# VectorE copies the last quarter of the turned queries, and GpSimd makes the low half of the next context ahead of the mask rows

## Chip, cores and metric

One Trainium2 chip; the program runs on all 8 of its cores, each with 8 of the 64 batch entries. The metric is the device time of the slowest core in microseconds (us).

## The reference

Per entry: 256 rows of 256 values (`x`), 120 context rows, 16 heads of width 16. Cut to what matters:

```
n   = layernorm(x)
q   = n @ Wq + bq ; k, v = ctx @ Wk + bk, ctx @ Wv + bv
att = where(causal & mask, q k^T / 4, -1e9) ; y = softmax(att) v
x   = x + tanh(g_x) * (y @ Wo + bo)
p   = softmax(layernorm(x) @ w_router)          # 16 experts, the best 2 of each row
x   = x + tanh(g_f) * sum over the 2 of  p * proj(silu(gate(.)) * fc(.))   # 32 places an expert
```

## The kernel before

Every engine has a program of its own, run in order; semaphores (the `Steps` objects) order the engines among each other. The eight entries of a core go through a loop `step(b)`, b from 0 to 7, which exists once for each engine. Step b runs attention for entry b, prepares entry b+1 (turned inputs, keys, values, queries), finishes entry b-1, and on VectorE and GpSimd begins entry b+2. Behind the loop come two groups of four entries through the experts, then the output rows are gathered and added. There is no planner: the order within a step is written out by hand.

Products that need more than one pass of precision are split in a high and a low half. For the context, ScalarE copies the high half (`split_context`, L495, its last work for entry b+2 in step b), and GpSimd subtracts it from the original (`low_context`, L367, the end of its step b). TensorE's `project_kv(b+1)` (L1166 to L1171) in the next step needs this, and the low half of the turned inputs by VectorE (`low_inputs`, L760, from a bank that ScalarE has copied at L499). `mask_rows` (L352 and L354, three operations) writes the mask of entry b+2, which is read two steps later.

The queries of entry b+1 are turned at the end of step b: `turn_q(b+1, t)` for the row half t = 0, 1, in two banks a and b each (L1204). ScalarE copies all four quarters to `qT` (L545): qT0a, qT0b, qT1a, qT1b. TensorE's `maxima` of units 0 to 3 read t = 0, those of units 4 to 7 t = 1. VectorE reduces each unit's bank (`maxima`, L754).

VectorE's step b ends with `turn_k(b+1)` (L811, L812), in step 4 the router's logits, then `norm_in(b+2)` (L722), and in step 5 `choose_first(0)` (L852 to L862), in step 6 `choose_second(0)` (L866 to L880). These choose the two experts of each row for the first four entries. TensorE's `rank(0)` (L1336) in step 7 stands between maxima(0, 1) and `heads_turned(6)` and waits for the second choice (`oh`, L879). ScalarE's `exponentials(0)` stands at the end of its step 5, and waits for L855.

Ahead of the loop, VectorE does `turn_k(0)`, `moments_in(1)` (L712), `norm_in(1)` (L722); GpSimd computes the scale between the last two (L360, L362).

Of the kernel before, what the change touches and what calls it, by code (L numbers as in the profile page):

```python
# [34 lines left out]
P = 128  # L35
# [17 lines left out]
LAST = B - 1  # L53
# [18 lines left out]
def build(nc, x, ctx_in, mask, g_x, g_f, Wk, bk, Wq, bq, Wv, bv, Wo, bo, w_r, w_fc, w_gate, w_proj,  # L72
          c_ident, c_upper, c_causal, c_iota, c_first, c_shift, out):
    st = ExitStack()
    with st:
# [6 lines left out]
        def steps(name, names):  # L82
            return Steps(sem(name), names.split())
# [138 lines left out]
        dve_n = steps("dve_n", "stats aggr")  # L222
        dve_a = steps("dve_a", "xn xl kf klo qf qhi1 qlo0 qlo1")
        dve_k = steps("dve_k", "kTb")
        dve_v = steps("dve_v", "v")
        gps_l = steps("gps_l", "cl")
        act_l = steps("act_l", "cT")
        act_a = steps("act_a", "xnT khi qhi0 kTa qT0a qT0b qT1a qT1b")
        pe_a = steps("pe_a", "xnT kv q kTa kTb qT0a qT0b qT1a qT1b")
        pe_b = steps("pe_b", " ".join(f"max{u}" for u in range(8)) + " shT0 shT1")  # L230
        dve_b = steps("dve_b", " ".join(f"max{u}" for u in range(8)))
# [100 lines left out]
        def _(gp):  # L332
# [77 lines left out]
            def step(b):  # L410
                prev, nxt, nxt2 = b >= 1, b + 1 < B, b + 2 < B
                if nxt2 and b != 1:
                    allowed(b + 2)
                if prev:
                    scale_out(b - 1)
                if nxt2 and b == 1:
                    allowed(b + 2)
                if nxt2:
                    scale_in(b + 2)
                    gp.wait_ge(dve_a.sem, dve_a.upto("xn", b + 2))  # L420
                if nxt:
                    with_bias(b + 1)
                if 2 <= b < GB + 2:
                    low_half(b - 2)
                if nxt2:
                    mask_rows(b + 2)
                    low_context(b + 2)

            nc.gpsimd.memset(ones[:, :], 1.0).then_inc(gps_c.sem, 1)
            nc.gpsimd.memset(power[:, :], -0.5)  # L430
# [41 lines left out]
        def _(act):  # L472
# [67 lines left out]
                nc.scalar.copy(kbd[QK:P, 1:8:2, 0:S2], blk[QK:P]).then_inc(act_a.sem, 1)  # L540

            def turn_q(b, t):
                for f in range(2):
                    act.wait_ge(pe_a.sem, pe_a.upto(f"qT{t}{'ab'[f]}", b))
                    nc.scalar.copy(qT[:, 4 * f:4 * f + 4, t * P:(t + 1) * P],  # L545
                                   ps["in"][f][:, :].rearrange("p (g t) -> p g t", g=4)).then_inc(act_a.sem, 1)
# [159 lines left out]
        def _(dve):  # L706
# [101 lines left out]
            def turn_k(b):  # L808
# [2 lines left out]
                V.tensor_copy(kbd[0:QK, 8:16:2, 0:S2], blk[0:QK])  # L811
                V.tensor_copy(kbd[QK:P, 9:16:2, 0:S2], blk[QK:P]).then_inc(dve_k.sem, 1)  # L812

            def heads_normed(b):

                yh = [bank[:, :].rearrange("p (h d) -> p h d", h=H) for bank in ps["out"]]
                for t in range(TT):
                    dve.wait_ge(pe_d.sem, pe_d.upto(f"yn{t}", b))
                    V.reciprocal(rden[:, t, :], yh[t][:, :, HD]).then_inc(dve_d.sem, 1)
                for t in range(TT):  # L820
                    dve.wait_ge(dve_d.sem, dve_d.upto(f"rd{t}", b))
                    V.tensor_tensor(heads(y[:, t, :]), yh[t][:, :, 0:HD],
                                    rden[:, t, :].unsqueeze(2).broadcast_to([P, H, HD]), ALU.mult).then_inc(dve_d.sem, 1)
# [187 lines left out]
            def step(b):  # L1011
                prev, cur, nxt, nxt2 = b >= 1, b < B, b + 1 < B, b + 2 < B
                if cur:
                    maxima(b, (0, 1))
                if nxt:
                    low_inputs(b + 1)
                if b == 0:
                    bias_v(0)
                    gated_bias()
                if cur:  # L1020
                    maxima(b, (2, 3))
                if b == 0:
                    rows(1)
                if prev:
                    heads_normed(b - 1)
                if nxt:
                    bias_k(b + 1)
                    bias_v(b + 1)
                if cur:
                    maxima(b, (4, 5))  # L1030
                    maxima(b, (6, 7))
                if nxt:
                    split_k(b + 1)
                if prev and cur:
                    residual(b - 1)
                if nxt:
                    bias_q(b + 1)
                if nxt2:
                    rows(b + 2)
                if prev and cur:  # L1040
                    norm_again(b - 1)
                if nxt:
                    split_q(b + 1)
                if nxt2:
                    moments_in(b + 2)
                if b == LAST:
                    positions(0)
                    for e in range(2):
                        dispatch(0, e)
                if nxt:  # L1050
                    turn_k(b + 1)
                if b == GB:
                    logits(0)
                if nxt2:
                    norm_in(b + 2)
                if b == 0:
                    tables()
                if b == GB + 1:
                    choose_first(0)
                if b == GB + 2:  # L1060
                    choose_second(0)
# [11 lines left out]
            split_q(0)  # L1073
            dve.wait_ge(gps_c.sem, gps_c.upto("zeros"))
            turn_k(0)
            moments_in(1)
            norm_in(1)
            for b in range(B):
# [53 lines left out]
        def _(pe):  # L1132
# [75 lines left out]
            def maxima(b, units):  # L1208

                s = b % 2  # L1210
                pe.wait_ge(gps_r.sem, gps_r.upto("maskneg", b))
                pe.wait_ge(dve_k.sem, dve_k.upto("kTb", b))
                for u in units:
                    t, quad = divmod(u, 4)
                    bank = score_banks[u % 4]
                    if quad == 0:
                        pe.wait_ge(act_a.sem, act_a.upto(f"qT{t}b", b))
                    if masked(b, u):
                        pe.wait_ge(act_f.sem, act_f.upto(f"mask{u}", b - 1))
                    elif u >= 4:  # L1220
                        pe.wait_ge(dve_b.sem, dve_b.upto(f"max{u - 4}", b))
                    elif u < 2:
                        pe.wait_ge(act_a.sem, act_a.upto("kTa", b))
                    elif b >= 1:
                        pe.wait_ge(act_s.sem, act_s.upto(f"e{u + 4}", b - 1))
                    if not masked(b, u):
                        mm(bank[:, 0:4 * SP2].rearrange("p (h k) -> p h k", h=4), bigident[:, :],
                           maskneg[:, s, t, :].unsqueeze(1).broadcast_to([P, 4, SP2]), start=True, stop=False)
                    for p in range(2):
                        g = 2 * quad + p  # L1230
                        ins = mm(bank[:, p * 2 * SP2:(p + 1) * 2 * SP2], qT[:, g, t * P:(t + 1) * P],  # L1231
                                 kbd[:, HP * g:HP * (g + 1), :].rearrange("p h k -> p (h k)"), start=False, stop=p == 1,
                                 skip_group_check=masked(b, u))
                    ins.then_inc(pe_b.sem, 1)
# [89 lines left out]
            def rank(g):  # L1324

                pe.wait_ge(dve_t.sem, dve_t.upto("oh2", g))
                if g == 0:
                    pe.wait_ge(act_a.sem, act_a.upto("qT1b", LAST))
                else:
                    pe.wait_ge(dve_m.sem, dve_m.upto("hid4", g - 1))  # L1330
                for t in range(TT):
                    for k in range(K):
                        dst = rank_bank[g][:, (t * K + k) * GB * E:(t * K + k + 1) * GB * E]
                        upto = [(upper, t, k)] + [(ones, v, k) for v in range(t)] + [(ones, v, 0) for v in range(TT) if k]
                        for n, (tri, v, c) in enumerate(upto):
                            ins = mm(dst, tri[:, :], oh[:, v, c].rearrange("p b e -> p (b e)"), start=n == 0,  # L1336
                                     stop=n == len(upto) - 1)
                ins.then_inc(pe_t.sem, 1)

            def dispatch(g, b):  # L1340

                pe.wait_ge(gps_h.sem, gps_h.upto("xl", g * GB + b))
                for t in range(TT):
                    pe.wait_ge(dve_p.sem, dve_p.upto(f"disp{b}{t}", g))
                    for c in range(CC):
                        if t == 0:
# [1 line left out]
                            if b >= 2:  # L1348
                                pe.wait_ge(act_m.sem, act_m.upto(f"xe{b - 2}{c}", g))
                            elif g == 0 and b == 0:  # L1350
                                pe.wait_ge(act_a.sem, act_a.upto(f"qT1{'ab'[c]}", LAST))
                                pe.wait_ge(act_d.sem, act_d.upto("x2T", LAST - 1))
                            elif g == 0:
                                pe.wait_ge(act_s.sem, act_s.upto(f"e{6 + c}", LAST))
                            elif b == 0:
                                pe.wait_ge(dve_m.sem, dve_m.upto(f"hid{E // 2 - 2 + c}", g - 1))
                            elif c == 0:
                                pe.wait_ge(act_m.sem, act_m.upto(f"xe{GB - 1}0", g - 1))
                            else:
                                pe.wait_ge(dve_m.sem, dve_m.upto(f"xe{GB - 1}1", g - 1))  # L1360
# [208 lines left out]
```

## Time and profile before

| | us |
|---|---|
| median of 3 runs | 265.76 (264.5 to 269.08) |
| the profiled execution | 263.29 |
| its span, slowest core (core 2) | 261.5 |
| spans of the eight cores | 255.7 to 261.5 |
| TensorE matmul busy | 235.2 (90%) |
| VectorE busy | 193.8 (74%) |
| ScalarE busy | 144.6 (55%) |
| GpSimd busy | 95.5 (37%) |

The profile is of one execution. The span runs from the first to the last instruction of a core. Matmuls overlap, their ends are modelled, and so a row's start is surer than its end. In the timelines below a row with x2 or x8 holds that many instructions, and what stands in brackets is the idle time of the engine ahead of it with what ended it. The loop of attention takes the time up to about 172 us.

### The profile page before, as it was taken

To read this page: it belongs to the slowest core of one execution; us is meant where nothing else is said; L and a number is where in the kernel's file an instruction comes from. 1 tells how busy PE (TensorE), PEld (TensorE's weight loads), DVE (VectorE), ACT (ScalarE), POOL (GpSimd) and SP (SyncE) were. 2 spreads that over 40 slices of the span, in tenths; PEclk is the share of its full clock that TensorE was granted. 3 is DMA by queue.
4 is the path that set the end of the run, shared out by engine and by line. 5 is a ranking of instruction groups with operands and counts; after the bars stand their busy time and mean duration, and the time that the engine had idled before them with its cause. 6 is when DMAs were issued, how large, how long until landed. Compare 5 with 4: busy or idle time off the path is not lost. (4 is left out here: it accounts for less than half of the span.)

```text
span 261.5 us, 5302 instructions; the slowest of 8 cores (255.7 to 261.5 us)
## 1 busy us (share of the span) xinstructions
PE 235.2 (90%) x2018; PEld 194.1 (74%) x2018; DVE 193.8 (74%) x471; ACT 144.6 (55%) x291; POOL 95.5 (37%) x143
## 2 busy tenths in 40 slices
PE   8777699999998998999998997999999898998793
PEld 2555578968977978968977976778988466994682
DVE  1287678887977978967999898355678894663965
ACT  2363297597597597587596595374234442234510
POOL 5266435125237146127135200100133085575320
PEclk9999999999999999999999999799999999999999
DMA  6891357623523723002000000000000471324435
GB/s 127 132 187 45 56 153 152 174 84 64 147 97 64 176 68 67 0 3 64 0 4 0 3 0 3 0 0 3 0 3 1 132 193 43 120 80 111 152 103 201
DMA packets 24824, 19.65 MB, mean 75 GB/s; under 512 B 4192, under 2 KB 24032, under 8 KB 24800
## 3 DMA queue, kind: packets, MB, share of 16 engines
q1 hardware_dynamic: 18896, 13.42, 20.2%
q10 hardware_dynamic: 4944, 3.28, 6.2%
q0 software_dynamic: 960, 2.62, 3.9%
q8 instruction: 16, 0.26, 0.4%
q14 instruction: 8, 0.07, 0.1%
HBM read 14.60 MB, written 4.72 MB: 74 GB/s over the span
## 5 line engine op out<-in xcount | busy, mean ns | idle before, releaser
L381 POOL TENSOR_TENSOR veps<-mv,epst 128x2 f32<-128x2 f32 x8 | 1.6, 197 | 68.2 <-DVE mv L717 68.2
L754 DVE TENSOR_REDUCE shiftq<-ps_score 128x4 fp32r<-128x480 f32 x32 | 19.5, 650 | 6.9 <-PE ps_score L1231 6.8
L532 ACT ACTIVATE work<-ps_score 120x512 f32<-120x512 f32 x32 | 17.6, 612 | 6.6 <-PE ps_score L1258 6.6
L754 DVE TENSOR_REDUCE shiftq<-ps_max 128x4 fp32r<-128x480 f32 x32 | 19.5, 651 | 1.1 <-PE ps_max L1231 1.1
L1409 PE MATMUL ps_out<-wp,hid 128*32 128x256 f32 x256 | 16.3, 383 | 2.9 <-DVE kcat L979 1.5
L1204 PEld LDWEIGHTS ps_in<-ident_r,qcat 128*128 128x128 f32 x128 | 12.1, 140 | 7.9 <-DVE qcat L804 3.6
L1257 PE MATMUL ps_score<-qT,kbd 128*120 128x256 f32 x64 | 16.4, 288 | 1.8 <-ACT shiftT L518 1.8
L545 ACT CAST qT<-ps_in 128x512 fp32r<-128x512 f32 x32 | 17.4, 605 | 0.9 <-PE ps_in L1204 0.9
L532 ACT ACTIVATE work<-ps_max 120x512 f32<-120x512 f32 x32 | 17.7, 627 | 0.0
L1294 PE MATMUL ps_out<-back_rows,turn_rows 128*128 128x256 f32 x64 | 16.8, 410 | 0.2 <-ACT turn_rows L555 0.2
L1271 PE MATMUL ps_out<-work,vext 120*32 120x256 f32 x256 | 16.9, 384 | 0.0
L1257 PE MATMUL ps_max<-qT,kbd 128*120 128x256 f32 x64 | 16.6, 293 | 0.0
L1204 PE MATMUL ps_in<-ident_r,qcat 128*128 128x128 f32 x128 | 14.4, 254 | 1.8 <-DVE qcat L804 1.4
L1258 PE MATMUL ps_max<-shiftT,shift 128*120 128x256 f32 x64 | 16.0, 281 | 0.0
L1258 PE MATMUL ps_score<-shiftT,shift 128*120 128x256 f32 x64 | 15.8, 281 | 0.0
L1170 PE MATMUL ps_in<-wkv,cT 128*120 128x512 f32 x42 | 11.5, 409 | 4.7 <-POOL cT L367 2.9
L518 ACT CAST shiftT<-ps_max 128x256 fp32r<-128x256 f32 x16 | 5.2, 376 | 17.7 <-PE ps_max L1241 17.7
L1409 PEld LDWEIGHTS ps_out<-wp,hid 128*32 128x32 f32 x256 | 7.5, 109 | 9.8 <-DVE hid L965 2.2
L1294 PEld LDWEIGHTS ps_out<-back_rows,turn_rows 128*128 128x128 f32 x64 | 12.5, 204 | 2.1 <-ACT turn_rows L555 0.4
L804 DVE SCALAR_TENSOR_TENSOR qcat<-rows_qy,qscale,qcat 128x256 fp32r<-128x256 f32 x32 | 13.5, 484 | 0.1
L1231 PE MATMUL ps_max<-kbd,qT 128*128 128x240 f32 x64 | 13.3, 324 | 0.0
L1231 PE MATMUL ps_score<-kbd,qT 128*128 128x240 f32 x64 | 13.3, 324 | 0.0
(223 smaller groups left out, 699.8 us busy)
## 6 DMA issues: line engine op xcount, KB each, us to landing
wg<-in_L_ffn_w_gate SPq DMA_DIRECT2D x4, 512.0 KB, 5.4
wf<-in_L_ffn_w_fc SPq DMA_DIRECT2D x4, 512.0 KB, 7.2
wp<-in_L_ffn_w_proj SPq DMA_DIRECT2D x4, 512.0 KB, 8.4
xin<-in_x ACTq DMA_DIRECT2D x6, 256.0 KB, 2.9
out<-x SPq DMA_DIRECT2D x5, 256.0 KB
outputs<-staged SPq DMA_DIRECT2D x2, 512.0 KB, 3.8
out<-x ACTq DMA_DIRECT2D x3, 256.0 KB
in_rows<-in_ctx ACTq DMA_DIRECT2D x6, 120.0 KB, 3.7
```

The costliest lines, as they stand in the source:

```text
L532: nc.scalar.activation(pT[0:S2, 2 * u:2 * u + 2, :], score_banks[u % 4][0:S2, :] .rearrange("p (h t) -> p h t", h=2), ACT.Exp).then_inc(ac ...
L545: nc.scalar.copy(qT[:, 4 * f:4 * f + 4, t * P:(t + 1) * P], ps["in"][f][:, :].rearrange("p (g t) -> p g t", g=4)).then_inc(act_a.sem, 1)
L754: V.tensor_reduce(shiftq[:, s, t, quad // 2, 4 * (quad % 2):4 * (quad % 2) + 4], score_banks[u % 4][:, 0:4 * SP2].rearrange("p (h k) -> p ...
L804: ins = V.scalar_tensor_tensor(qcat[:, t, :, r, :], heads(qf[:, t, :]), qscale[:, b % 2, t:t + 1], qcat[:, t, :, 0, :], ALU.mult, ALU.subt ...
L1170: ins = mm(ps["in"][0][0:S2, :], cT[:, x, c, :], wkv[:, w, c, :], start=n == 0, stop=n == len(pairs) - 1)
L1204: ins = tr(ps["in"][f][:, g * P:(g + 1) * P].bitcast(F32R), flat(qcat[:, t])[:, (4 * f + g) * P:(4 * f + g + 1) * P], ident_r[:, :])
L1231: ins = mm(bank[:, p * 2 * SP2:(p + 1) * 2 * SP2], qT[:, g, t * P:(t + 1) * P], kbd[:, HP * g:HP * (g + 1), :].rearrange("p h k -> p (h k) ...
L1257: mm(dst, kbd[:, h, 0:S2], qT[:, u, :], start=True, stop=False)
L1258: ins = mm(dst, shift[:, h % MH, :], shiftT[:, h // MH, :], start=False, stop=True)
L1271: ins = mm(bank[32 * j:32 * (j + 1), (g % 2) * T:(g % 2 + 1) * T], vext[:, b % 2, 4 * g + j, :], pT[0:S2, 4 * g + j, :], start=True, stop= ...
L1294: ins = mm(ps["out"][1][:, t * C:(t + 1) * C], yT[:, c, t * P:(t + 1) * P], wo[:, c, :], start=c == 0, stop=c == CC - 1)
L1409: ins = mm(ps["out"][f][j * CAP:(j + 1) * CAP, (q % 2) * C:(q % 2 + 1) * C], hid[:, e, b * CAP:(b + 1) * CAP], wp[:, e, :], start=True, st ...
```

## The change

VectorE copies qT1b, under a semaphore of its own (`dve_h`), and ScalarE no longer does. VectorE's new `turn_q(b+1)` stands behind `norm_in(b+2)` and ahead of `tables`, `choose_first` and `choose_second`; for entry 0 it stands between `turn_k(0)` and `moments_in(1)`. The waits of TensorE for this quarter follow. In GpSimd's step, `low_context` and `mask_rows` change places.

```diff
         dve_k = steps("dve_k", "kTb")
+        dve_h = steps("dve_h", "qT1b")
-        act_a = steps("act_a", "xnT khi qhi0 kTa qT0a qT0b qT1a qT1b")
+        act_a = steps("act_a", "xnT khi qhi0 kTa qT0a qT0b qT1a")
@@ GpSimd, step(b)
                 if nxt2:
+                    low_context(b + 2)
                     mask_rows(b + 2)
-                    low_context(b + 2)
@@ ScalarE
             def turn_q(b, t):
-                for f in range(2):
+                for f in range(2 - t):
@@ VectorE
+            def turn_q(b):
+                dve.wait_ge(pe_a.sem, pe_a.upto("qT1b", b))
+                V.tensor_copy(qT[:, 4:8, P:2 * P], ps["in"][1][:, :].rearrange("p (g t) -> p g t", g=4)).then_inc(dve_h.sem, 1)
+
@@ VectorE, step(b)
                     norm_in(b + 2)
+                if nxt:
+                    turn_q(b + 1)
                 if b == 0:
                     tables()
@@ VectorE, ahead of the loop
             turn_k(0)
+            turn_q(0)
             moments_in(1)
             norm_in(1)
@@ TensorE, maxima(b, units)
                     if quad == 0:
-                        pe.wait_ge(act_a.sem, act_a.upto(f"qT{t}b", b))
+                        pe.wait_ge(act_a.sem, act_a.upto(("qT0b", "qT1a")[t], b))
+                    if u == 4:
+                        pe.wait_ge(dve_h.sem, dve_h.upto("qT1b", b))
@@ TensorE, rank(0)
-                    pe.wait_ge(act_a.sem, act_a.upto("qT1b", LAST))
+                    pe.wait_ge(dve_h.sem, dve_h.upto("qT1b", LAST))
@@ TensorE, dispatch(0, 0)
-                                pe.wait_ge(act_a.sem, act_a.upto(f"qT1{'ab'[c]}", LAST))
+                                pe.wait_ge(act_a.sem, act_a.upto("qT1a", LAST))
+                                pe.wait_ge(dve_h.sem, dve_h.upto("qT1b", LAST))
```

## Rows read from the trace of the kernel before

**Rows 1.** Waits: who waited for whom, us in total, times, longest.
```profile
PEld ps_in L1170 <- POOL cT L367: 5.2, 6, 1.4
...
PE ps_in L1170 <- POOL cT L367: 2.9, 5, 0.7
...
PE ps_in L1170 <- DVE xnT L760: 1.8, 2, 1.2
```
**Rows 2.** Timeline of TensorE in step 3: start us, us, instruction, idle before.
```profile
82.16 1.66 PE L1170 MATMUL ps_in<-wkv,cT 128*120 128x512 f32 x6 [0.71 <-POOL cT L367]
...
85.68 1.89 PE L1294 MATMUL ps_out<-back_rows,turn_rows 128*128 128x256 f32 x8
```
**Rows 3.** Timeline of GpSimd at the end of its step 2.
```profile
79.78 0.59 POOL L352 TENSOR_TENSOR maskneg<-back_rows,anyk 128x240 bf16<-128x240 f32 x1
...
81.41 0.69 POOL L367 TENSOR_TENSOR cT<-in_rows,cT 128x240 fp32r<-128x240 f32 x1
```
**Rows 4.** Timeline of ScalarE, same stretch.
```profile
79.12 0.45 ACT L495 CAST cT<-in_rows 128x240 fp32r<-128x240 f32 x1
79.75 0.59 ACT L499 CAST xnT<-ps_in 128x512 fp32r<-128x512 f32 x1 [0.19 <-PE ps_in L1153]
...
82.74 1.05 ACT L525 ACTIVATE ps_max<-maskneg 128x480 f32<-128x480 bf16 x2
...
84.84 0.58 ACT L555 COPY turn_rows<-ps_out 128x512 f32<-128x512 f32 x1
```
**Rows 5.** Timeline of VectorE, same stretch.
```profile
78.88 1.22 DVE L754 TENSOR_REDUCE shiftq<-ps_score 128x4 fp32r<-128x480 f32 x2 [1.68 <-PE ps_score L1231]
80.37 0.69 DVE L760 TENSOR_TENSOR xnT<-ps_in,xnT 128x512 fp32r<-128x512 f32 x1 [0.27 <-ACT xnT L499]
```
**Rows 6.** Groups by line and shape: busy us, mean ns, idle before.
```profile
L955 DVE COPY work<-ps_max 128x512 f32<-128x512 f32 x2 | 1.4, 691 | 2.8 <-PE ps_max L1362 2.8
```
**Rows 7.** Timeline of TensorE ahead of the loop.
```profile
17.60 0.94 PE L1204 MATMUL ps_in<-ident_r,qcat 128*128 128x128 f32 x8 [0.43 <-ACT qT L545]
```
**Rows 8.** Timeline of VectorE ahead of the loop.
```profile
18.30 0.75 DVE L712 BATCH_NORM_STATS2 stat<-xin 128x6 f32<-128x256 f32 x2
...
20.72 0.73 DVE L722 TENSOR_SCALAR turn_rows<-xin,mv,rstd 128x256 f32<-128x256 f32 x2 [1.38 <-issue]
```
**Rows 9.** Timeline of GpSimd ahead of the loop.
```profile
19.65 0.20 POOL L360 TENSOR_TENSOR veps<-mv,epst 128x2 f32<-128x2 f32 x1
```
**Rows 10.** Timeline of VectorE, ends of step 5 and of step 6.
```profile
135.63 0.28 DVE L853 TENSOR_REDUCE gm<-glog 128x8 f32<-128x128 f32 x1
...
137.28 1.26 DVE L857 SCALAR_TENSOR_TENSOR eq<-glog,first 128x128 f32<-128x128 f32 x1
...
154.64 0.29 DVE L868 SCALAR_TENSOR_TENSOR p<-oh,prob 128x128 f32<-128x128 bf16 x1
...
156.26 0.29 DVE L879 TENSOR_TENSOR oh<-eq,wm 128x128 bf16<-128x128 f32 x1
```
**Rows 11.** Timeline of TensorE, ends of steps 5 and 6, and step 7.
```profile
135.99 0.94 PE L1204 MATMUL ps_in<-ident_r,qcat 128*128 128x128 f32 x8
...
155.63 0.93 PE L1204 MATMUL ps_in<-ident_r,qcat 128*128 128x128 f32 x8
...
157.59 0.22 PE L1336 MATMUL ps_in<-oh,upper 128*128 128x64 bf16 x2
...
162.98 3.57 PE L1294 MATMUL ps_out<-back_rows,turn_rows 128*128 128x256 f32 x8 [0.22 <-ACT turn_rows L555]
```
**Rows 12.** Timeline of GpSimd, end of step 5.
```profile
137.05 1.35 POOL L388 TENSOR_TENSOR xl<-xn,xh 128x512 fp32r<-128x512 f32 x1
```
**Rows 13.** One line's instructions: ns min/median/max, first and last start us.
```profile
L857 DVE SCALAR_TENSOR_TENSOR eq<-glog,first x2: 291/776/1261, 137.3 to 196.2; 128x128 f32<-128x128 f32 x2
```
**Rows 14.** Windows: us, busy PE, PEld, DVE, ACT, POOL, granted clock, DMA.
```profile
160.00:162.00 2.00, 0.62 (x6) 0.43 (x5) 2.00 (x7) 1.14 (x2) 0.00 (x0) 1.00 0.00 0
...
164.00:166.00 2.00, 2.00 (x7) 1.56 (x6) 0.00 (x0) 0.00 (x0) 0.00 (x0) 0.50 0.00 0
```

## The prediction

> **What bounds the kernel now.** I read the page first: its chain ends in the expert phase and goes back over TensorE, so the attention steps are to be read from waits and from the timelines. The list of waits comes second. In it the reader is to see one wait of TensorE in the attention steps that repeats and has a GpSimd cause: the key and value projection (L1170) waits for the low half of the context (L367), 2.9 us in five waits on the matmul side; the weight-load side shows 5.2 us in six, the longest 1.4. The sixth is step 6, where the matmul side has its longest wait for VectorE instead, 1.2 us for L760 [rows 1]. The timeline of TensorE comes third, over the whole of step 3. TensorE is filled from end to end; the only hole is the 0.71 us ahead of the projection at 82.16, so TensorE was ready at 81.45 [rows 2]. So a step is set by TensorE's queue plus that hole, and time taken from ScalarE alone buys nothing.
>
> **Part 1, the low context moved ahead of the mask rows.** Nothing is added. GpSimd's mask rows start at 79.78, and the low context starts at 81.41 and ends at 82.10, which is what TensorE waits for [rows 3]. The input it needs from ScalarE is ready at 79.12 + 0.45 = 79.57 [rows 4]. In the new order it runs from 79.8 to 80.5, ahead of TensorE's 81.45. The next thing late is VectorE's low half of the turned inputs (L760), which ends at 80.37 + 0.69 = 81.06 [rows 5]; that is in time too. ScalarE comes next: its masks end at 82.74 + 1.05 = 83.79, then come the high keys (L504, taken as the 0.6 us that ScalarE's copies of that size take in these rows) and the turned heads (0.58), so about 84.95 [rows 4]; attend starts at 85.68 today [rows 2]. That allows 0.7 us a step, just the hole. I take 3.1 us for the five steps (the hole's 2.9, a little more because a weight load may start before the last matmul has ended); the ends are 2.4 (ScalarE holds some of it back) and 3.8 (5.2 less 1.4). The mask rows end 0.7 us later, but their readers come two steps later, and GpSimd has idle time behind them: this costs nothing, and if that cover were gone, the 0.7 us.
>
> **Part 2, the last quarter of the queries copied by VectorE.** ScalarE loses eight copies of about 0.6 us. VectorE gains eight, PSUM to SBUF, 128x512. The nearest row is its own copy of that size out of PSUM, 0.69 us [rows 6]. From below 0.6 where copies follow closely, from above 0.7. I take 0.69.
> By the Trainium skill (VectorE: DVE Perf Modes, section on the TRN2 errata) such a copy takes (120 + 512) cycles at 0.96 GHz, an estimate of 0.66 us, against (172 + 512) at 1.2 GHz, 0.57 us, on ScalarE: a rule that speaks against the move. With it the sum would change by 0.03 us a copy.
>
> In a plain step the copy is hidden. VectorE today is idle until 78.88, when the first maximum is ready [rows 5]; the quarter is turned at about 78.4, so the copy ends at 79.1 and the two reductions, 1.2 us with it, at 80.3. The next instruction waits anyway for ScalarE's 79.75 + 0.59 = 80.34 [rows 4]. Cost zero; with that cover gone it would be 0.2 us a step.
>
> But the wait stands in VectorE's in-order queue, and in three places independent work, which today fills the idle time, is queued behind it.
>
> Start: the first entry's quarter is turned at 17.60 + 0.94 = 18.54 [rows 7]. Today the moments of entry 1 start at 18.30, and its normalized rows at 20.72, after GpSimd's two operations that start at 19.65 [rows 8, 9]. With the copy until 19.25 the moments end near 20.25, 0.9 later; GpSimd, which was itself busy until 19.65, starts 0.63 later. TensorE is idle there for these rows, so +0.6 us (0 to 0.9).
>
> Step 5: choose_first (L853 to L862) starts at 135.63; its L857 ends at 137.28 + 1.26 = 138.54 and two operations of about 0.3 follow, so it ends near 139.2 after 3.6 us [rows 10]. It goes behind a quarter that is turned at 135.99 + 0.94 = 136.93 [rows 11], hence it starts at about 137.6. Its two slow operations are slow because of GpSimd: L857 lasts until 138.54, and GpSimd's subtraction ends at 137.05 + 1.35 = 138.40 [rows 10, 12]; the same line took 0.29 us in the second group [rows 13]. Started later it meets less of that: L855 until about 138.5, L857 blocked by the low context until about 139.2, two short operations until 139.85. So the next maxima start 0.6 us later; unblocked 0.2, with today's full 3.6 it is 1.9. This delay reaches TensorE whole, for in this step the projection already waits for VectorE [rows 1]. I take +0.6.
> By the Trainium skill (GPSIMD Engine Reference, section Key points) GpSimd contends with VectorE instructions that have two SBUF inputs or run in a two-port mode; the rows on L857 agree. By the rule this term is the 0.6, without it the 0.2.
>
> Step 6: choose_second (L868 to L880) starts at 154.64, and the second choice (L879) ends at 156.55 [rows 10]. Its quarter is turned only at 155.63 + 0.93 = 156.56 [rows 11]; copy until 157.25, the same 1.91 us of choosing until 159.15. TensorE's rank matmuls, which read that, start at 157.59 today [rows 11] and would start at 159.2: **+1.6 us** (1.3 to 1.7), and all of step 7 is queued behind them.
>
> **Sum.** -3.1 + 0 + 0.6 + 0.6 + 1.6 = -0.3 us. The profiled execution took 263.29 us (span 261.5 and 1.8 around it), which gives 263.0. The median of the runs shown is 2.47 us above that execution; against it the forecast is 265.76 - 0.3, about 265.4. Change by the ends: -3.8 + 0 + 0.2 + 1.3 = -2.3 and -2.4 + 0.9 + 1.9 + 1.7 = +2.1.
>
> **Rivals.**
> 1. Faster: the delayed choosing is taken up by slack. For it: TensorE has slack in step 7 all the same, busy for only 0.62 us from 160 to 162 [rows 14]. If the 1.6 and the 0.6 of steps 6 and 5 vanish in such holes, -3.1 + 0.6 = -2.5 remains: 263.3. Against it: the rank matmuls stand ahead of everything in step 7 and that hole is itself at the end of a chain that begins behind them.
> 2. Slower, by the clock. In step 7 the granted clock fell to 0.50 from 164 to 166 us, the 1.2 GHz level, after the hole just named [rows 14], and eight attend matmuls took 3.57 us against 1.89 in a full-speed step [rows 2, 11]: 1.7 us. The new 1.6 us of waiting lies just before this stretch. If the clock falls earlier for it, or once more, it costs 1.7 more: +1.4, 267.2. It decides against the change as soon as the added half-speed time is over 0.6 us. Against it: the hole ahead of the drop does not itself grow by the change.
> 3. The change does not do what it says: the projection still waits, for the low inputs (81.45 - 81.06, 0.4 us of slack only) or ScalarE's heads, and half the gain is gone. -1.5 + 0.6 + 0.6 + 1.6 = +1.3: 267.1.
>
> **Chances.** Forecast 0.50 (its own range 264.3 to 266.5), rival 1 0.20, rival 2 0.17, rival 3 0.13. The range takes in all of them and the bounds: 262.9 to 268.0. Two per cent, about what a measurement of this kernel can tell from no change, is 5.3 us. No case reaches it; a clock lost or kept on several stretches could. Faster by over 2% 0.06, within 2% 0.87, slower by over 2% 0.07.
>
> **What the changed profile would show.** The wait of L1170 for L367 is gone in steps 1 to 5, and the distance between two such projections has shrunk by about 0.7 us. VectorE's copy takes 0.69 and is followed at once by the first reduction. The rows of entry 1 start 0.6 later. In step 6 the projection's wait for VectorE grows by about 0.6. The rank matmuls wait 1.6 for L879. I am wrong if the projection waits for L760 in plain steps, if the rank matmuls do not wait, or if the copy takes over 0.8 us beside GpSimd.

## The result and the profile after

| | before | after |
|---|---|---|
| median of 20 runs, us | 264.22 | 265.6 |
| range, us | 261.91 to 269.11 | 263.52 to 267.3 |
| ratio, 95% interval | | 1.0062 [1.0032, 1.0091] |
| profiled run's span, us | 261.5 | 265.4 |

The changed kernel is slower by 0.62%, 1.6 us of 264.22. The forecast was 0.3 us less. It is a small change, within two per cent, but its interval excludes no change, and it is on the other side. Medians are of all runs; the ratios, the mean clocks and the mean spans count only runs in which no die was slowed and which lie at most 1.5% above the fastest of their kernel.

Most of the mechanism is where the prediction put it. The rows are from the timelines of TensorE of core 3, which ran the attention loop without a half-speed stretch behind its first step. A row's brackets hold the idle time ahead of it.

```profile
20.61 0.63 PE L1161 MATMUL ps_in<-ident,turn_rows 128*128 128x128 f32 x4 [1.95 <-DVE turn_rows L723]
...
22.73 2.88 PE L1178 MATMUL ps_in<-wkv,cT 128*120 128x512 f32 x6 [0.63 <-DVE xnT L761]
...
39.92 0.60 PE L1161 MATMUL ps_in<-ident,turn_rows 128*128 128x128 f32 x4
...
60.95 1.54 PE L1178 MATMUL ps_in<-wkv,cT 128*120 128x512 f32 x6
...
79.31 1.54 PE L1178 MATMUL ps_in<-wkv,cT 128*120 128x512 f32 x6
...
97.66 1.54 PE L1178 MATMUL ps_in<-wkv,cT 128*120 128x512 f32 x6
...
137.91 1.62 PE L1178 MATMUL ps_in<-wkv,cT 128*120 128x512 f32 x6 [1.74 <-DVE xnT L761]
...
155.93 0.23 PE L1346 MATMUL ps_in<-oh,upper 128*128 128x64 bf16 x2 [1.72 <-DVE oh L884]
```

Four things are to be seen. The hole of [rows 2] ahead of the projection (now L1178) is gone in steps 2 to 4, and the projections follow each other in 18.4 us (97.66 - 79.31), where this core took 19.0 before. In step 1 this core had no such hole before. The rows of entry 1 (L1161) are waited for 1.95 us. In step 6 the projection waits 1.74 us for VectorE, 0.5 more than the 1.2 of [rows 1]. The rank matmuls (L1346) wait 1.72 us for the second choice, where there was no wait [rows 11]. And there is a fifth: the projection of step 0 took 2.88 us, twice the others, because the clock had fallen.

VectorE on the same core, from its timeline:

```profile
58.09 0.69 DVE L817 CAST qT<-ps_in 128x512 fp32r<-128x512 f32 x1
58.70 1.21 DVE L755 TENSOR_REDUCE shiftq<-ps_score 128x4 fp32r<-128x480 f32 x2
60.03 0.69 DVE L761 TENSOR_TENSOR xnT<-ps_in,xnT 128x512 fp32r<-128x512 f32 x1
...
133.16 0.69 DVE L817 CAST qT<-ps_in 128x512 fp32r<-128x512 f32 x1 [1.26 <-PE ps_in L1212]
133.76 0.27 DVE L858 TENSOR_REDUCE gm<-glog 128x8 f32<-128x128 f32 x1
134.07 0.60 DVE L860 TENSOR_TENSOR glog<-glog,gm 128x128 f32<-128x128 f32 x1
134.71 0.68 DVE L862 SCALAR_TENSOR_TENSOR eq<-glog,first 128x128 f32<-128x128 f32 x1
...
153.36 0.69 DVE L817 CAST qT<-ps_in 128x512 fp32r<-128x512 f32 x1 [2.04 <-PE ps_in L1212]
```

The copy takes 0.69 us, as [rows 6] said, also beside GpSimd, and the reduction follows at once. In step 5 the slow operation of [rows 10] (1.26) now takes 0.68: it meets GpSimd's 0.75 us subtraction instead of the 1.35 us one, as the prediction had it. Before the change, the choosing ran in the idle times of 1.26 and 2.04 us that now stand ahead of the copies.

What the prediction gave no term is the clock. These are the windows of the changed kernel from 14 to 40 us, one row a core; the columns are the window, the busy time of TensorE, its weight loads, VectorE, ScalarE and GpSimd, then the granted clock, the DMA share and GB/s.

```profile
14.00:40.00 26.00, 22.04 (x163) 18.06 (x163) 18.85 (x48) 13.55 (x29) 13.00 (x19) 0.87 0.37 104
14.00:40.00 26.00, 19.79 (x143) 16.07 (x140) 20.10 (x50) 13.06 (x27) 13.50 (x21) 0.93 0.41 109
14.00:40.00 26.00, 20.27 (x146) 16.40 (x145) 19.97 (x50) 12.70 (x26) 13.55 (x21) 0.93 0.38 96
14.00:40.00 26.00, 21.28 (x165) 17.33 (x166) 19.72 (x51) 14.33 (x31) 13.11 (x20) 0.93 0.36 103
14.00:40.00 26.00, 19.42 (x123) 16.09 (x125) 18.67 (x49) 11.64 (x25) 12.51 (x20) 0.87 0.44 110
14.00:40.00 26.00, 21.03 (x152) 17.09 (x153) 19.42 (x48) 13.64 (x30) 12.40 (x19) 0.87 0.44 122
14.00:40.00 26.00, 21.76 (x169) 17.92 (x170) 19.72 (x50) 14.05 (x30) 13.50 (x20) 0.93 0.47 121
14.00:40.00 26.00, 20.57 (x160) 16.81 (x158) 19.01 (x48) 13.78 (x29) 12.67 (x19) 0.93 0.45 114
```

No core held its full clock here; before, three of the eight did. Summed over windows of 2 us (one less the granted clock, doubled, by the window: the time at 1.2 in place of 2.4 GHz), a core of the profiled run spent 5.6 us of its first 40 at half speed, against 3.4 before.

### The profile page after: what moved, and what is told of

Its sections match the earlier page's. It is cut to its first block and busy times, and to the rows that moved or that the text cites. A ratio compares the mean times of both kernels' runs of the same rounds, so it can differ in the third digit from the quotient of the medians.

```text
span 265.4 us, 5302 instructions; the slowest of 8 cores (254.4 to 265.4 us)
## 1 busy us (share of the span) xinstructions
PE 237.3 (89%) x2018; PEld 196.3 (74%) x2018; DVE 196.7 (74%) x479; ACT 140.3 (53%) x283; POOL 95.8 (36%) x143
## 5 line engine op out<-in xcount | busy, mean ns | idle before, releaser
L1420 PE MATMUL ps_out<-wp,hid 128*32 128x256 f32 x256 | 17.3, 398 | 4.3 <-DVE th L968 2.1
L1267 PE MATMUL ps_score<-qT,kbd 128*120 128x256 f32 x64 | 17.1, 299 | 1.8 <-ACT shiftT L519 1.8
L1268 PE MATMUL ps_score<-shiftT,shift 128*120 128x256 f32 x64 | 16.5, 289 | 0.0
L1304 PE MATMUL ps_out<-back_rows,turn_rows 128*128 128x256 f32 x64 | 15.4, 384 | 0.2 <-ACT turn_rows L556 0.2
L546 ACT CAST qT<-ps_in 128x512 fp32r<-128x512 f32 x24 | 13.6, 603 | 0.9 <-PE ps_in L1212 0.9
L1267 PEld LDWEIGHTS ps_score<-qT,kbd 128*120 128x120 f32 x64 | 12.2, 190 | 2.2 <-ACT shiftT L519 2.2
L519 ACT CAST shiftT<-ps_max 128x256 fp32r<-128x256 f32 x16 | 5.2, 377 | 15.6 <-PE ps_max L1251 15.6
L376 POOL TENSOR_TENSOR xb<-xin,biases 128x512 f32<-128x512 f32 x8 | 10.5, 1308 | 7.6 <-DVE turn_rows L723 7.6
```

Of the source, the lines that this page charges most:

```text
L546: nc.scalar.copy(qT[:, 4 * f:4 * f + 4, t * P:(t + 1) * P], ps["in"][f][:, :].rearrange("p (g t) -> p g t", g=4)).then_inc(act_a.sem, 1)
L1267: mm(dst, kbd[:, h, 0:S2], qT[:, u, :], start=True, stop=False)
L1268: ins = mm(dst, shift[:, h % MH, :], shiftT[:, h // MH, :], start=False, stop=True)
L1304: ins = mm(ps["out"][1][:, t * C:(t + 1) * C], yT[:, c, t * P:(t + 1) * P], wo[:, c, :], start=c == 0, stop=c == CC - 1)
L1420: ins = mm(ps["out"][f][j * CAP:(j + 1) * CAP, (q % 2) * C:(q % 2 + 1) * C], hid[:, e, b * CAP:(b + 1) * CAP], wp[:, e, :], start=True, st ...
```

## The experiments

Two numbers come back in what follows. The loop time is measured on each core from the first matmul of the turned inputs of entry 2 (near 41 us) to the first attend matmul behind the loop (near 180 us), less half of the half-speed time in between, as the median of the eight cores of the profiled run: the queues without the clock and without the start. The mean clock is over all cores of all counted runs of a kernel. Before: loop 139.75 us, mean clock 0.989 to 0.990 (11 to 25 runs, three times). The changed kernel: loop 139.4 us, mean clock 0.984 (19 runs).

**1. The GpSimd order alone.**

```diff
                 if nxt2:
+                    low_context(b + 2)
                     mask_rows(b + 2)
-                    low_context(b + 2)
```

> The kernel before with the GpSimd order changed and nothing else. The queue theory (the new order takes 3 us of waiting out of steps 1 to 5, and VectorE's new wait gives 2.8 us back) expects 3 us less than before, a ratio near 0.989, L1170's wait for L367 at most 1 us in sum in steps 1 to 5, since ScalarE's high half comes 0.6 us later than in the changed kernel. The rival, that the order on GpSimd gains next to nothing because ScalarE or VectorE ends just behind it, expects 0.997 to 1.003.

261.3 us against 264.36, ratio 0.9852 [0.9807, 0.9897]. The loop took 137.5 us, 2.3 less than before. The waits that are left:

```profile
PE ps_in L1170 <- DVE xnT L760: 1.7, 2, 1.3
```

There is no wait for L367 in the list. So this half of the change is a gain, in the upper part of what was expected for the ratio, but the loop shows 2.3 us of it. Over all cores the mean span fell by 2.3 us too (258.0 to 255.8); that the slowest core gained 3.9 (2.7 to 5.1 by the interval) is not explained by the loop and stays open.

**2. The copy on VectorE alone** (the changed kernel with GpSimd's old order).

```diff
                 if nxt2:
-                    low_context(b + 2)
                     mask_rows(b + 2)
+                    low_context(b + 2)
```

> The changed kernel with GpSimd's order of before: the copy on VectorE alone. The queue theory expects 2.8 us from the three places in VectorE's queue, and 1 us more if the longer hole at the start takes TensorE's clock down on more cores: a ratio of 1.010 to 1.016. The rival, that the moved copy is hidden everywhere and the loss comes from the GpSimd order, expects 1.000 to 1.003.

266.73 us, ratio 1.0084 [1.0034, 1.0134], the mean span over the cores 2.7 us longer, the mean clock 0.986. The loop took 141.7 us, 2.0 more than before. The ratio is under the range expected, whose lower end its interval takes in. The loss is in the copy's half, and the rival falls: its highest ratio, 1.003, is just under the interval, and the loop is longer. The 2.0 us in the loop are the two terms of steps 5 and 6, forecast as 2.2. The halves add up: -2.3 + 2.0 = -0.3 is what the changed kernel's loop shows (139.4 against 139.75).

**3. The first copy behind norm_in(1).**

```diff
             turn_k(0)
-            turn_q(0)
             moments_in(1)
             norm_in(1)
+            turn_q(0)
```

> The changed kernel with VectorE's first copy moved behind norm_in(1), ahead of the loop; all else as changed. The queue theory expects 0.6 us less than the changed kernel by the queue and about 1 us less by the clock, which fell in the first 36 us in 11 stretches over the eight cores against 7 before: a ratio to before of 0.999 to 1.001 and a mean clock over the cores nearer that of before. If the start matters only by its 0.6 us, 1.004. If the loss is in the copies themselves, 1.006.

265.59 us, ratio 1.0019 [0.9971, 1.0066]. The mean clock is 0.986, hardly nearer to that of before, and its first 40 us had 5.1 us a core at half speed. The interval holds the expectation of the queue (1.000) and that of no effect (1.006). Inconclusive in time, a miss on the clock: shortening this hole by 0.6 us did not bring the clock back. It was no clean test of the hole, for the copy now holds up what VectorE does next, and two later waits of TensorE grew with it, here on core 7, from the 0.63 and 1.14 us of the changed kernel:

```profile
24.24 1.63 PE L1178 MATMUL ps_in<-wkv,cT 128*120 128x512 f32 x6 [0.96 <-DVE xnT L761]
...
29.92 0.54 PE L1251 MATMUL ps_max<-ident_r,shiftq 128*128 128x128 f32 x4 [1.61 <-DVE shiftq L755]
```

**4. All copies behind the independent work** (that of 3, and in the step):

```diff
-                if nxt:
-                    turn_q(b + 1)
                 if b == 0:
                     tables()
...
                 if b == GB + 2:
                     choose_second(0)
+                if nxt:
+                    turn_q(b + 1)
```

> The changed kernel with every copy of VectorE behind the independent work: behind norm_in(1) at the start, behind choose_first and choose_second in steps 5 and 6. The queue theory expects the 0.6 at the start and 1.3 to 1.6 of step 6 back, while step 5 keeps 0.65 (there the copy itself now delays the maxima): about -2.1 us against before, and the clock back up, a ratio of 0.990 to 0.993. If the price is the 0.69 us copy itself and not its place, the ratio stays at 1.003 to 1.006.

Ratio 0.9864 [0.9808, 0.992], from four counted runs, lower than expected; the loop took 137.9 us, 1.5 less than the changed kernel's. The same eight copies of 0.69 us, placed behind the work instead of ahead of it, leave a kernel that is faster than the one before. It is the place that costs. The clock did not come back here either (0.986), against the expectation; the two waits at the start are as long as in 3.

**5. VectorE copies for entries 1 to 5 only**, ScalarE for 0, 6 and 7.

```diff
-                for f in range(2 - t):
+                for f in range(2 if b in (0, 6, 7) else 2 - t):
...
-                if nxt:
+                if nxt and b + 1 not in (6, 7):
                     turn_q(b + 1)
...
-            turn_q(0)
             moments_in(1)
```

> The changed kernel, but ScalarE copies the last quarter for entries 0, 6 and 7, and VectorE only for entries 1 to 5, where nothing is queued behind the wait but the step-0 table. The queue theory expects the copy to be free there: the time of the kernel with the GpSimd order alone, a ratio of 0.985 to 0.990. If the 0.69 us copies cost something in plain steps too, 0.992 to 1.000 (five steps at 0.2 to 0.7 us).

262.34 us, ratio 0.9914 [0.9871, 0.9957], between the two expectations. The loop decides: 137.35 us, that of the GpSimd order alone (137.5). In the five plain steps the copy is free, which is what the prediction said, and it also gains nothing there.

**6. The copies behind the choosing, the start as in the change** (the step's part of 4 alone).

> The changed kernel with the copies behind choose_first and choose_second, the copy at the start left where the change put it. The queue theory expects the rank matmuls' 1.7 us wait gone, and the same 0.6 in step 5 and at the start: 1.2 to 1.6 us less than the changed kernel, a ratio of 0.996 to 1.001. With the clock theory on top (the hole ahead of the rank matmuls takes the clock down behind it on some cores) up to 0.8 us less again, and no core at half speed from 156 to 168 us.

264.62 us, ratio 1.0024 [0.9988, 1.006]: the upper half of its interval is over what was expected. The loop took 137.8 us, 1.6 less than the changed kernel's, so the wait of the rank matmuls for the second choice is gone as expected, but the mean clock fell to 0.982. Four of the eight cores had a half-speed stretch between 136 and 147 us, behind the wait for L761 in step 6 (1.9 us here). The expectation of no half speed from 156 to 168 us held; it had moved to the next hole.

**7. The hole ahead of the rank matmuls filled.** The matmuls write a bank that the next maxima start anew; their results are used by nothing.

```diff
                 if b == LAST:
+                    pe.wait_ge(act_s.sem, act_s.upto("e6", b - 1))
+                    keep_warm(7)
                     rank(0)
```

> The changed kernel with seven matmuls without use in TensorE's wait ahead of the rank matmuls (1.5 us of the 1.7). They shorten no wait. The clock theory expects the half-speed stretches of step 7 to go, a mean clock up by 0.001 to 0.002 and 0.3 to 0.8 us less than the changed kernel (a ratio of 1.003). The queue theory alone expects the changed kernel's time, 1.006, and the same mean clock.

264.83 us, ratio 1.0018 [0.9985, 1.0051], mean clock 0.985. From the timeline of TensorE, its slowest core:

```profile
155.77 1.68 PE L1168 MATMUL ps_max<-ones 128*128 128x512 bf16 x7
157.65 0.23 PE L1346 MATMUL ps_in<-oh,upper 128*128 128x64 bf16 x2 [0.20 <-DVE oh L884]
...
163.05 1.99 PE L1304 MATMUL ps_out<-back_rows,turn_rows 128*128 128x256 f32 x8 [0.23 <-ACT turn_rows L556]
```

Work without use fills a hole that stays as long as it was, and the attend matmuls (L1304) run at full speed. That row alone is no evidence: on the slowest core of the changed kernel, with the hole open, they did too.

```profile
164.18 1.99 PE L1304 MATMUL ps_out<-back_rows,turn_rows 128*128 128x256 f32 x8 [0.23 <-ACT turn_rows L556]
```

The ratio is under the 1.003 that the clock theory expected, but its interval takes that in and overlaps that of the changed kernel. The mean clock moved by 0.001. By itself this run suggests, it does not show.

**8. Both holes filled** (7, and at the start):

```diff
+                if b == 0:
+                    keep_warm(6)
                 if nxt:
                     turn_inputs(b + 1)
```

> The same, with six more matmuls without use in TensorE's hole ahead of the turned inputs of entry 1 (1.3 of the 1.9 us). The clock theory expects fewer half-speed stretches in the first 40 us than the changed kernel's 5.6 us a core, and a further 0.5 to 1 us less: 1.000 to 1.003. The queue theory alone expects no difference to the changed kernel, 1.006.

263.03 us, ratio 0.9951 [0.9911, 0.999], mean clock 0.991. The changed kernel with thirteen useless matmuls is faster than the changed kernel, with intervals that do not meet, and faster than the kernel before. Against 7 the intervals meet, but the mean span over the cores fell from 259.3 to 257.8 us. The same windows as above:

```profile
14.00:40.00 26.00, 21.80 (x170) 17.80 (x169) 18.72 (x48) 13.66 (x30) 13.01 (x19) 0.93 0.36 98
14.00:40.00 26.00, 20.52 (x161) 15.79 (x160) 20.64 (x52) 13.64 (x29) 13.74 (x22) 1.00 0.48 123
14.00:40.00 26.00, 21.07 (x170) 16.91 (x171) 19.57 (x50) 14.45 (x31) 13.09 (x21) 1.00 0.37 105
14.00:40.00 26.00, 21.09 (x168) 16.25 (x167) 19.81 (x49) 14.49 (x31) 13.85 (x21) 1.00 0.44 108
14.00:40.00 26.00, 21.86 (x162) 17.01 (x160) 19.60 (x49) 12.84 (x27) 13.18 (x21) 1.00 0.30 86
14.00:40.00 26.00, 21.64 (x175) 17.16 (x174) 19.62 (x51) 14.22 (x30) 13.27 (x20) 1.00 0.40 110
14.00:40.00 26.00, 20.81 (x153) 16.51 (x156) 19.58 (x49) 13.28 (x29) 11.61 (x19) 0.93 0.48 113
14.00:40.00 26.00, 21.29 (x173) 17.14 (x174) 19.54 (x51) 14.50 (x30) 13.28 (x20) 1.00 0.49 133
```

Six cores keep the full clock where none did; 1.3 us a core at half speed in the first 40 us against 5.6. The loop, less the clock, is the changed kernel's (139.35 against 139.4): no wait was shortened. So half speed costs time here and useless work gets it back, and the queue theory alone falls.

The fill tells what the start does. In the profiled runs a half-speed stretch began between 20 and 26 us, behind the start's hole, on 13 of 24 cores with the hole of the change (the changed kernel, 6, 7), on 3 of 24 with the shorter hole of before (before, 1, 5), and on 1 of 24 with a filled hole (8, 9, 10).

**9 to 11. The fill on the GpSimd order; the start's fill alone on the change; the change once more.** 9 is experiment 1 with the `keep_warm(6)` of 8, 10 is the changed kernel with it.

> GpSimd's order alone, with six matmuls without use in TensorE's hole of 1.3 us ahead of the turned inputs of entry 1 (they take 1.3 us, so they may put the inputs back by 0.1). The clock theory expects the half-speed time of the first 40 us to fall from 3 to 5 us a core to 1 to 2, and the kernel to take 1 us less than with the order alone: 0.980 to 0.986. If the clock in the first 40 us is no matter of this hole, the time of the order alone, 0.985 to 0.990.

262.38 us, ratio 0.9879 [0.9795, 0.9963] from four counted runs, half-speed time in the first 40 us 2.1 us a core, mean clock 0.991. The clock did what was expected; the time did not get under the GpSimd order alone (0.9852), from which it is not told apart.

> The changed kernel with the filling matmuls at the start alone, none ahead of the rank matmuls. With both holes filled the kernel had half-speed time of 1.3 us a core in the first 40 us against 5.6 and a ratio of 0.995. If the start does it all, 0.995 to 0.999 here; if the two holes share it, 0.999 to 1.002; if neither, 1.006.

265.08 us, ratio 1.0123 [1.0026, 1.0219] from five counted runs: over all that was expected, though the interval takes in 1.006 and all of the changed kernel's. Half-speed time in the first 40 us was 2.6 us a core and the mean clock 0.988, as the clock theory wants it, but the time does not show it. The hole ahead of the rank matmuls was open, and five of the eight cores fell to half speed between 134 and 172 us. Its slowest core:

```profile
156.19 0.23 PE L1346 MATMUL ps_in<-oh,upper 128*128 128x64 bf16 x2 [1.72 <-DVE oh L884]
...
160.26 0.66 PE L1297 MATMUL ps_out<-ident,rows_qy 128*128 128x128 f32 x4 [1.38 <-DVE rows_qy L827]
...
161.59 3.50 PE L1304 MATMUL ps_out<-back_rows,turn_rows 128*128 128x256 f32 x8 [0.23 <-ACT turn_rows L556]
```

3.50 us for the eight matmuls that take 1.99 in experiment 7. The fall comes behind a second hole, of 1.38 us, that every kernel here has.

> The changed kernel as it is, beside the filled ones on the same chip: the base for them. 1.003 to 1.009, mean clock 0.984.

266.13 us, ratio 1.0052 [0.9988, 1.0116] from six counted runs, mean clock 0.986: near the first ratio, though this interval takes in 1. Of the counted runs the medians of 9, 10 and 11 are 260.8, 264.4 and 264.3 us: 10 and 11 are not told apart, and filling the start alone is not shown to pay.

Half-speed stretches from 134 to 172 us, cores of the profiled runs without those of 2 and 11, which do not count: with the rank hole open (the changed kernel, 3, 10) 10 of 24; with it filled (7, 8) 2 of 16; where VectorE's wait holds up no choosing (before, 1, 5, 9) 3 of 32. In 4 and 6 the copy still delays step 6, and it is 7 of 16. Of the ten, four begin at the end of the rank hole, which happens on none of the other 48 cores of this comparison; the other six (with the only one of the changed kernel) begin behind the 1.38 us hole, as on 5 of those 48.

## Why the prediction was wrong

By its own steps:

- **The GpSimd order, -3.1 us: right in kind, mis-sized, and a step that failed.** The loop gained 2.3 us (experiment 1). The waits were read from the slowest core, which had five of them, 2.9 us. Six of the eight cores had four, none in step 1; core 3 of the kernel before, the waits and its projection in step 1:

```profile
PE ps_in L1170 <- POOL cT L367: 2.5, 4, 0.7
```

```profile
42.66 1.55 PE L1170 MATMUL ps_in<-wkv,cT 128*120 128x512 f32 x6
```

  So 2.5 us was to be had on most cores, and the order closed these holes: from step 2 on, two projections are 18.4 us apart where it was 19.0. The 0.2 us that the prediction added for the weight loads does not show either. The chain that was to bound it, ScalarE's masks, does bite, but on single cores. Core 5 of the changed kernel shows how, in the timelines of ScalarE's queue and of TensorE in step 4:

```profile
98.00 1.44 ACTq L480 DMA_DIRECT2D msk<-in_mask_BxSxS_bf  x1
```

```profile
101.24 0.89 PE L1241 MATMUL ps_score<-kbd,qT 128*128 128x240 f32 x4 [0.56 <-ACT ps_score L526]
```

  Issuing the mask's DMA took 1.44 us instead of 0.48, ScalarE's masks came that much later, and TensorE, which had slack behind the old hole, now waited 0.56. That such an issue is long on some cores and steps is seen, before the change too; why, was not tried. Two of the eight cores had such a step 4, too few to move the median, so this is not the 0.8 us.
- **The copy free in plain steps: right.** Experiment 5.
- **Start +0.6: right.** The hole was 1.32 us before and is 1.95, both on core 3.
- **Steps 5 and 6, +0.6 and +1.6: right.** The waits grew by 0.5 and by 1.7; experiment 2 shows 2.0 for both in the loop. That VectorE's slow operation is slow through GpSimd held too: 0.68 us in place of 1.26. The Trainium skill (GPSIMD Engine Reference, section Key points) says that GpSimd contends with VectorE instructions that have two SBUF inputs. The trace agrees, with 0.68 us beside the shorter GpSimd operation and 1.26 beside the longer one.
- **The clock, no term at all: the other step that failed.** The prediction had it as rival 2, at 1.7 us and with a chance of 0.17, against it "the hole ahead of the drop does not itself grow by the change", and it looked only at step 7. There the sentence holds for six of the ten drops counted above; four came behind the hole that did grow, and the start was not looked at. Over all cores of the counted runs the half-speed time, (1 - clock) x span x 2, is 8.2 us a core in the changed kernel (7.3 when run again), and 5.3 to 5.7 in the three groups of runs of the kernel before, 5.5 over all 50. If half of the 2.7 us between them is lost, that is 1.4 us, and this is a bound from above, for TensorE can have slack behind a slow stretch. It had at the start. Core 3 of the kernel before, at full clock, for comparison with the rows at 20.61 and 39.92 of the changed kernel above:

```profile
21.20 0.63 PE L1153 MATMUL ps_in<-ident,turn_rows 128*128 128x128 f32 x4 [1.32 <-DVE turn_rows L722]
...
40.48 0.60 PE L1153 MATMUL ps_in<-ident,turn_rows 128*128 128x128 f32 x4
```

  From one to the next it is 19.28 us, and 19.31 in the changed kernel, whose projection in between took 2.88 us: the waits that follow took the slow matmuls in (TensorE's wait for L519 is 0.19 us there, and 1.28 on core 7, which ran this stretch at full speed). A stretch in step 7 costs 1.4 us: core 7 of the changed kernel, which has one, takes 46.9 us from the turned inputs of step 6 to the end of the loop, where the others need 45.5.

Without the clock the measured terms give -2.3 + 0.6 + 2.0 = +0.3 us: the forecast's gain is gone by the mis-sized order alone. Measured is 1.6 on the slowest core, and 0.8 to 1.4 in the mean span over the cores (259.3 against 257.9 to 258.5). The rest, 0.5 to 1.1 in the mean and 1.3 on the slowest core, is what is left for the clock. That the change lost clock is shown by the mean clock (0.984 against 0.989 to 0.990), and that half speed costs time by experiment 8; how much of the change's loss it is, is only had as this rest and not shown by itself.

Open: how much of the clock's loss belongs to the start and how much to step 7. Stretches that begin from 28 to 34 us do cost time (20.5 us to the next entry's rows in place of 19.3, before the change on core 4), but they fell on 13 of 24 cores with the start of before, on 11 with that of the change and on 6 with the fill. So part of what the fill gains in 8 was lost before the change too. Experiment 10, which was to tell, is not told apart from the changed kernel; and the GpSimd order alone had 5.1 us of half speed in the first 40 us in its profile without any change at the start, so single profiles scatter by as much as the effect.

The best versions are the GpSimd order alone (0.9852 [0.9807, 0.9897]) and, not told apart from it, all copies behind the independent work (0.9864 [0.9808, 0.992]). Both are faster than the two kernels compared here.

## What to carry to other kernels

When work moves to an engine whose queue runs in order, its wait moves with it: look at what stands behind the wait in each odd step, the first and the last ones above all, since a copy that is free in the plain steps cost 2.6 us in three places here. Put the waiting instruction behind whatever is ready. Read a repeated wait on several cores, not on the slowest alone, before you multiply it by the number of steps. And count a longer hole in TensorE's work twice: once for its length and once for the clock behind it, less what later waits take in. Useless matmuls in the hole are a cheap test of which of the two it is.

## What was not expected of the hardware

The same hole in TensorE's work was followed by a fall of the clock to 1.2 GHz on some cores and not on others, in the same program and the same run: the start's hole of about 1.95 us on 13 of 24 cores, the rank hole of 1.72 us on 4 of 24. With useless matmuls in the hole it was 1 of 24 and 0 of 16, and the kernel with both filled had a ratio of 0.9951 against 1.0062. A half-speed stretch right behind the start's hole lengthened the projection from 1.6 to 2.9 us and still cost nothing (19.31 us to the next entry's rows against 19.28). The issue of one DMA of 30 KB on ScalarE's queue took 0.48 us in most steps and up to 1.6 us in single ones, before the change too.
